# Order of a graph attention kernel at its seams: first flags, masks and constants, weight turns and the last pair's banks

### Which function is being tuned?

```python
def _gat_attention(self_feat, cond_adj, label_bias, Wq, bq, Wk, bk, Wout, bout):
    ng = min(20, N); kv = self_feat[:, :ng]
    qh = (self_feat @ Wq.T + bq).reshape(B, N, H, dh)
    kh = (kv @ Wk.T + bk).reshape(B, ng, H, dh)
    aff = jnp.einsum('bnhd,bmhd->bnhm', qh, kh) * (1.0 / np.sqrt(dh))
    mask = cond_adj[:, :, None, :] > 0
    aff = jnp.where(mask, aff, NEG) + label_bias[:, :, None, :]
    w = jax.nn.softmax(aff, axis=-1)
    out_t = jnp.einsum('bnhm,bmf->bnhf', w, kv)
    return (jnp.einsum('bnhf,hgf->bnhg', out_t, Wout) + bout.reshape(H, F // H)).reshape(B, N, F)

row_zero = v.sum(-1) == 0
q_exp = jnp.where(row_zero[..., None], 0.0, q[:, None, :])
self_feat = jnp.concatenate([v, q_exp], axis=-1) @ W_self.T + b_self
output = self_feat
for d in range(2):
    A = (adj_f if d == 0 else jnp.swapaxes(adj_f, 1, 2))[:, :, :20, :]
    output += _gat_attention(self_feat, A.sum(-1), A @ w_bias + b_bias, ...)   # weights of direction d
out = v + jax.nn.relu(output)
```

### Which lines change?

- VectorE makes the first pair's flags before the last half's values instead of behind them. The second direction's first mask comes ahead of the first direction's, one value later. In the loop's first slots flags stand before the turn of the pair.
- The second pair's row sums are loaded and summed in the last half; the first constants are loaded before value 5 instead of value 7. Clearing of the constants' tiles is split in another way.
- In the first half of the second stage, TensorE does the next sums and the first feature product ahead of the projections.
- ScalarE evicts the late pair's second part of turned weights ahead of the first exponentials.
- The mask turn takes 128 rows instead of 80; the rows beyond 80 are cleared once.
- The last pair turns its weights into banks 0 to 3, both halves in a row. VectorE clips and adds the input in one instruction; ScalarE and GpSimd do neither for this pair.

```diff
--- before.py
+++ after.py
...
@@ -661,9 +661,11 @@
                 sp.wait_ge(pe_feat, C * HALVES)
                 sp.wait_ge(f_low, C * HALVES)
                 v["late_loads"](sp)
+            if last:
+                v["second_rows"](sp)
             for m in range(NK):
                 d, c = m // C, m % C
-                if last and m == NK - 1:
+                if last and m == 5:
                     v["first_constants"](sp)
                 sp.wait_ge(v_turned, NK * n + m + 1)
                 for k in range(NQ):
@@ -748,6 +750,8 @@
             constant_sums(n, 5)
             if not tail:
                 turn_x(blk + 1, n + 2, par)
+            if last:
+                v["early_flags"](dve)
             for m in range(NK):
                 dve.wait_ge(kv_out, 2 * NK * n + NK + m + 1)
@@ -759,12 +763,12 @@
                     constant_sums(n, 6 + m)
                 if last and m == 3:
                     turn_constants(n)
-                if last and m == 4:
+                if last and m == 5:
                     v["early_weights"](dve)
-                if last and m == 5:
-                    v["early_mask"](dve)
+                if last and m == 6:
+                    v["early_mask"](dve, 1)
             if last:
-                v["early_flags"](dve)
+                v["early_mask"](dve, 0)
             else:
                 turn_constants(n)
             if tail and not last:
@@ -934,8 +938,8 @@
                     x_cast(n + 2, par, m)
                 if m == (2 if last else 5):
                     constants_high(n)
-            if tail and not last:
-                v["early_sums"](act)
+            if tail:
+                v["early_sums"](act, 1 if last else 0)
         for j in range(C):
             feature_high(0, 0, j)
@@ -1010,12 +1014,17 @@
                     free(n, par, FEAT_SLOT[jo], first, last)
                     features(n + 1, 1 - par, jo)
+            if first:
+                next_sums()
+                next_features(0)
             pe.wait_ge(f_low, C * (n + 1))
             project(0)
             project(1)
-            next_sums()
+            if not first:
+                next_sums()
             project(2)
-            next_features(0)
+            if not first:
+                next_features(0)
             project(3)
             next_features(1)
             project(4)
@@ -1067,7 +1076,7 @@
     vb = sb("vb", [P, N], F32)
     cn = sb("cn", [P, N], F32)
     m0s = sb("m0s", [P, EDGE, NG], F32)
-    m1r = sb("m1r", [EDGE * NG, N], F32)
+    m1r = sb("m1r", [P, N], F32)
     nzm = sb("nzm", [P, AGES, P], BF16)
     sums = sb("sums", [P, 2], F32)
     nzf = sb("nzf", [P, WIN], F32)
...
@@ -1144,6 +1155,10 @@
     def out_bank(p, b):
         return bank[5 - AGES * PAIRS % 2] if closing(p) and b == 0 else OUT
+
+    def turn_bank(p, b, part):
+
+        return bank[2 * b + part] if closing(p) else TURN
     class Pair:
@@ -1312,22 +1327,27 @@
     def count_and_weigh(dve, g, d):
         R, X = shape_of(d)
         dve.wait_ge(adj_loaded[d], (16, 16 * EDGE)[d] * (g + 1))
-        if d == 1:
-            dve.wait_ge(m_done[0], g + 1)
+        first = isinstance(g, int) and g == 0
+        if d == (0 if first else 1):
+            dve.wait_ge(m_done[1 - d], g + 1)
         elif due(g):
+            if isinstance(g, int) and g == 1:
+                dve.wait_ge(m_done[0], g)
             dve.wait_ge(m_done[1], g)
         nc.vector.tensor_reduce(cn[0:R, 0:X], edges[d][:], AX.X, ALU.add).then_inc(edge_sum, 1)
-        dve.wait_ge(edge_sum, 2 * g + d + 1)
+        place = 2 * g + (1 - d if first else d) + 1
+        dve.wait_ge(edge_sum, place)
         nc.vector.tensor_tensor(edges[d][:].bitcast(F32), edges[d][:],
                                 wb[0:R, :].unsqueeze(1).to_broadcast([R, X, L]), ALU.mult).then_inc(weighed, 1)
     def total_and_mask(dve, g, d):
         R, X = shape_of(d)
-        dve.wait_ge(weighed, 2 * g + d + 1)
+        place = 2 * g + (1 - d if isinstance(g, int) and g == 0 else d) + 1
+        dve.wait_ge(weighed, place)
         nc.vector.tensor_reduce(vb[0:R, 0:X], edges[d][:].bitcast(F32), AX.X, ALU.add).then_inc(bias_sum[d], 1)
         nc.vector.tensor_scalar(cn[0:R, 0:X], cn[0:R, 0:X], 0.0, MASKED, ALU.is_le, ALU.mult).then_inc(masked, 1)
         dve.wait_ge(bias_sum[d], g + 1)
-        dve.wait_ge(masked, 2 * g + d + 1)
+        dve.wait_ge(masked, place)
         if d == 0:
             if due(g):
...
@@ -1347,16 +1367,16 @@
     def early_weights(dve):
         dve.wait_ge(edge_consts, 32)
-        count_and_weigh(dve, 0, 0)
-
-    def early_mask(dve):
-        total_and_mask(dve, 0, 0)
+        count_and_weigh(dve, 0, 1)
+
+    def early_mask(dve, d):
+        if d == 0:
+            count_and_weigh(dve, 0, 0)
+        total_and_mask(dve, 0, d)
     def early_flags(dve):
-        dve.wait_ge(set_once, 3)
+        dve.wait_ge(set_once, 4)
         nonzero_rows(dve, Pair(0, 0))
-        count_and_weigh(dve, 0, 1)
-        total_and_mask(dve, 0, 1)
     def row_sums(act, p):
         act.wait_ge(xs_loaded, 16 * p.n + 16)
@@ -1365,12 +1385,13 @@
         for b in range(2):
             nc.scalar.activation(xs[:, b, :], xs[:, b, :], ACT.Copy, accum_out=sums[:, b:b + 1]).then_inc(summed, 1)
-    def early_sums(act):
-        row_sums(act, Pair(0, 0))
+    def early_sums(act, n):
+        row_sums(act, Pair(0, n))
     def early_clear(pool):
+        pool.memset(m1r[:], 0.0).then_inc(set_once, 1)
         pool.memset(nzm[:], 0.0).then_inc(set_once, 1)
-        pool.wait_ge(set_once, 1)
+        pool.wait_ge(set_once, 2)
         for b in range(2):
             pool.memset(nzm[:, :, ZK * b:ZK * b + 2], 1.0).then_inc(set_once, 1)
@@ -1384,6 +1405,9 @@
         sp.wait_ge(bias_sum[0], 1)
         load_edges(sp, 1, 0)
+
+    def second_rows(sp):
+
         sp.wait_ge(summed, 2)
         load_sum_rows(sp, Pair(0, 1))
@@ -1401,7 +1425,10 @@
             sp.wait_ge(s, 16 * DIRS * C * v["KBLOCKS"])
         def store(p, b):
-            sp.wait_ge(res_ready, 2 * p.n + b + 1)
+            if closing(p):
+                sp.wait_ge(last_ready, b + 1)
+            else:
+                sp.wait_ge(res_ready, 2 * p.n + b + 1)
             sp.dma_start(v["out"][bass.ds(2 * p.n + b, 1)].rearrange("b n f -> (b n) f"),
                          res[:, p.par, b, :]).then_inc(out_stored[p.par], 16)
...
@@ -1508,12 +1535,21 @@
             dve.wait_ge(sum_ready, n + 1)
             nc.vector.reciprocal(rs[:, b, :], sm[:, b, :]).then_inc(rs_ready, 1)
+        def finish_last(p, b):
+
+            dve.wait_ge(out_taken, 2 * p.n + b + 1)
+            dve.wait_ge(xk_loaded[p.par], 16 * (p.half + 1))
+            nc.vector.scalar_tensor_tensor(out=res[:, p.par, b, :], in0=res[:, p.par, b, :], scalar=0.0,
+                                           in1=xk[:, p.par, b, :], op0=ALU.max, op1=ALU.add).then_inc(last_ready, 1)
+
         def take_out(p, b):
             n = 2 * p.n + b
             dve.wait_ge(c_scaled, n + 1)
             dve.wait_ge(pe_out, n + 1)
             nc.vector.tensor_tensor(res[:, p.par, b, :], out_bank(p, b), res[:, p.par, b, :], ALU.add).then_inc(out_taken, 1)
+            if closing(p):
+                finish_last(p, b)
         def slot(t):
             soft, late = t.back(3), t.back(4)
@@ -1533,11 +1569,15 @@
             if t.back(1).real():
                 add_masks(t, 1)
             if nxt.real():
-                if not (isinstance(nxt.k, int) and nxt.n == 0):
+                starting = isinstance(nxt.k, int) and nxt.n < AGES
+                if starting and nxt.n > 0:
+                    nonzero_rows(dve, nxt)
+                if not (starting and nxt.n == 0):
                     dve.wait_ge(rows_loaded[nxt.par], 16 * NQ * (nxt.half + 1))
                     if soft.real():
                         dve.wait_ge(x_low, 2 * soft.n + 2)
                     turn_pair(dve, nxt, range(C))
+                if not starting:
                     nonzero_rows(dve, nxt)
             g = edge_group(t if t.c % 2 == 0 else t.back(1))
             if has_edges(g) and due(g):
@@ -1558,12 +1598,13 @@
     def gpsimd_program(pool):
         pool.wait_ge(v["kv_out"], 4 * DIRS * C * v["KBLOCKS"])
         pool.memset(zc[:, 0].bitcast(F32), 0.0).then_inc(zc_cleared, 1)
-        pool.memset(zc[:, 1:AGES].bitcast(F32), 0.0).then_inc(zc_cleared, 1)
+        pool.memset(zc[:, 1].bitcast(F32), 0.0).then_inc(zc_cleared, 1)
         for s in v["k_stored"]:
             pool.wait_ge(s, 16 * DIRS * C * v["KBLOCKS"])
         for s in v["v_stored"]:
             pool.wait_ge(s, 32 * DIRS * C * v["KBLOCKS"])
         pool.memset(vbd[:], 0.0).then_inc(cleared, 1)
+        pool.memset(zc[:, 2:AGES].bitcast(F32), 0.0).then_inc(zc_cleared, 1)
         def low(p, b):
...
@@ -1652,7 +1693,8 @@
                 act.wait_ge(pe_out, n - 1)
             act.wait_ge((pe_ta, pe_tb)[part], n + 1)
             lo, hi = PARTS[part]
```

(41 more changed lines are left out.)

### What does the profiler show before the change?

One profiled execution on the slowest core, in us unless ns is written; L12 is line 12 of the kernel. 1 busy time (PEld: TensorE's weight loads), 2 busy tenths in 40 slices (PEclk: granted clock), 3 DMA queues, 4 the chain that ended last, 5 costly groups with the idle time before them and its releaser, 6 DMA issues.

```text
span 1794.0 us, 44643 instructions
## 1 busy us (share of the span) xinstructions
PE 1752.1 (98%) x14424; PEld 1587.9 (89%) x14424; DVE 1115.7 (62%) x1809; ACT 945.1 (53%) x1647; POOL 798.6 (45%) x718
## 2 busy tenths in 40 slices
PE   8999999969999999999999999999999999999996
PEld 5899999968888888888888888888888888888885
DVE  2667676866666666666666666666666666666532
ACT  2344444435555555555555555555555555555543
POOL 0545554304444444444444444444444444444454
PEclk9999999979999999999999999999999999999999
DMA  7133334456556464655555656565555656565431
GB/s 209 50 86 87 97 103 116 120 139 168 148 156 182 141 182 146 168 154 156 154 155 154 162 148 173 148 183 153 156 170 146 170 156 160 154 155 161 131 95 64
DMA packets 291516, 258.07 MB, mean 144 GB/s; under 512 B 105968, under 2 KB 221936, under 8 KB 291312
## 3 DMA queue, kind: packets, MB, share of 16 engines
q1 hardware_dynamic: 277920, 244.97, 48.8%
q10 hardware_dynamic: 13392, 10.51, 1.8%
HBM read 199.25 MB, written 56.10 MB: 142 GB/s over the span
## 4 chain that ended last, share of the span: by engine, by line
PE 91%; issue 3%; DVE 2%; DMA 1%; POOL 1%; ACT 1%; SPq 1%; POOLq 0%; ACTq 0%; DVEq 0%
PE bank L1755 31%; PE bank L1774 21%; PE low_banks L1729 10%; PE bank L1795 9%; PE low_banks L974 7%; PE bank L1787 4%; PE bank L974 3%; PE bank L1749 2%; PE bank L488 2%; PE bank L1802 1%; POOL kv_prod L825 1%; PE low_banks L464 1%; DMA stage<-in_L_cond_Wq 0%; DMA v_dram<-kv_vt 0%; DMA xs<-in_x 0%
## 5 line engine op out<-in xcount | busy, mean ns | idle before, releaser
L1755 PE MATMUL bank<-kx,xt_main 128*128 128x160 f32 x4096 | 604.0, 301 | 0.0
L1755 PEld LDWEIGHTS bank<-kx,xt_main 128*128 128x128 f32 x4096 | 580.0, 192 | 2.8
L1596 POOL TENSOR_TENSOR res<-res,xk 128x512 f32<-128x512 f32 x128 | 164.0, 1281 | 441.6 <-ACT res L1635 441.6
L1655 ACT ACTIVATE wtt<-bank 128x384 f32<-128x384 f32 (+1 forms) x256 | 109.8, 429 | 435.1 <-PE bank L1787 435.1
L1490 DVE TENSOR_TENSOR sc<-bank,masks 128x320 f32<-128x320 f32 x256 | 125.8, 491 | 328.4 <-PE bank L1755 326.4
L1642 ACT ACTIVATE kx<-low_banks 128x1920 f32<-128x1920 f32 (+1 forms) x193 | 305.0, 1580 | 40.9 <-PE low_banks L1729 40.9
L1578 POOL TENSOR_TENSOR sc<-sc,mx 128x640 f32<-128x640 f32 x128 | 160.2, 1272 | 303.8 <-DVE mx L1502 303.8
L1774 PE MATMUL bank<-ws_h,xh_main 128*128 128x512 f32 x512 | 220.7, 431 | 3.4 <-DVE res L1516 3.4
L1774 PE MATMUL bank<-ws_l,xh_main 128*128 128x512 f32 x512 | 203.2, 397 | 0.0
L1774 PE MATMUL bank<-ws_h,xl_main 128*128 128x512 f32 x512 | 201.4, 393 | 0.0
L1729 PE MATMUL low_banks<-key_tile,a_rows 32*128 32x160 f32 (+3 forms) x4288 | 199.5, 313 | 1.6 <-ACT kx L1642 0.9
(11 more groups left out here) (144 smaller groups left out, 2935.8 us busy)
## 6 DMA issues: line engine op xcount, KB each, us to landing
rows_main<-in_x SPq DMA_DIRECT2D x256, 128.0 KB, 3.6
xs<-in_x SPq DMA_DIRECT2D x64, 512.0 KB, 4.9
xk<-in_x SPq DMA_DIRECT2D x64, 512.0 KB, 3.9
res<-c_dram SPq DMA_DIRECT2D x64, 512.0 KB, 5.5
out<-res SPq DMA_DIRECT2D x128, 256.0 KB, 3.0
adj<-in_mask_BxSxSx_ik SPq DMA_DIRECT2D x32, 440.0 KB, 5.0
adj<-in_mask_BxSxSx_ik SPq DMA_DIRECT2D x128, 110.0 KB
vbd<-v_dram SPq DMA_DIRECT2D x768, 10.0 KB
```

The lines of the kernel that those rows point to most:

```text
L1596: pool.tensor_tensor(res[:, p.par, b, :], res[:, p.par, b, :], xk[:, p.par, b, :], ALU.add).then_inc(res_ready, 1)
L1755: mm = nc.tensor.matmul(dst, xt[:, j, p.ring + b, :], kx[:, t.par, :, 2 * j:2 * j + 2, w * NG:w * NG + NG] .rearrange("p r c m -> p c r m" ...
```

### How fast was the old version?

| | us |
|---|---|
| time, median of 3 | 1792.34 |
| the profiled execution's own time | 1795.76 |
| its span | 1794.0 |
| TensorE busy, share of the span | 1752.1, 98% |
| VectorE (DVE), ScalarE (ACT), GpSimd (POOL) busy | 1115.7, 945.1, 798.6 |
| TensorE busy in 600 to 1600 (1000 long), granted clock | 998.90, 1.00 |
| TensorE busy in 340 to 360 (20 long), granted clock | 17.41, 0.99 |
| TensorE busy in 360 to 380 (20 long), granted clock | 10.57, 0.67 |
| TensorE busy in 380 to 400 (20 long), granted clock | 16.29, 0.83 |
| TensorE busy in 1760 to 1780 (20 long), granted clock | 15.93, 1.00 |
| TensorE busy in 1780 to 1794 (14 long), granted clock | 5.01, 0.73 |

### What was predicted before the run?

The prediction took the kernel as bound by TensorE, 98% busy, with time to win only where it stands still: flags 6.5, clock 1.5, first half 2 and end 6.5 sum to 16.5 us, so 1776 us, range 1769 to 1785.

### Did it help?

The edit hardly moved the run time (-0.36%).

The changed kernel takes 1787.05 us (median of 22 runs) against 1793.87 us for the kernel before in the same rounds: ratio 0.9964, 95% interval 0.9956 to 0.9972, or about 6.5 us (5.0 to 7.9). The profiled execution has a span of 1786.3 us and TensorE is busy for 1750.2 us of it. The forecast was 16 us faster, 1776 us.

A forecast was written before the change was run, and what follows sets the result against it.

The forecast's parts named there:

- counted at 8 us: Seam between key stage and loop: 6.5 us from the waits for flags and 1.5 us from the granted clock.
- sums and one feature product now stand ahead of the projection that waits 2.3 us: 2 us: First half of the second stage: work moved ahead of the projection that waits for kv_fl gains 2 us.
- I count 6.5 of the 10.0 us: Seam: of TensorE's 10.0 us waiting in three places for DVE's flags, earlier flags, sums and constants win 6.5 us.
- 1.5 us of that back: Seam: granted clock is lower among the pauses, 16 score matmuls take 4.10 us against 2.17 later; 1.5 us returns.
- DVE's mask work would stay: Seam: what stays of the flag waits is DVE's own string of mask work, unchanged in length.
- 6.5 us forecast: End: last pair's turns in four banks, matmuls ending near 1783.2, and one DVE pass of some 0.7 us: together 6.5 us.
- it waits for nobody, so I count it as zero: Steady loop: earlier weight eviction and full 128-row mask turns only move work on engines with slack; counted as zero.
- The fear that the eviction would open a gap of 0.4 us in each slot: Loop: eviction delays the softmax chain, 0.4 us TensorE gap in some 60 slots, 24 us, about 1800 us; chance slower 0.03.

### Why was the prediction wrong?

The forecast was 16 us faster, 1776 us, in a range up to 1785; the kernel became 6.5 us faster, 1787.05 us. **The main cause is that the reordering of the first half costs 4.7 us instead of giving 2, and that the reordering of the seam, counted at 8 us, gives 0.5 us, which cannot be told from nothing (from 2.9 faster to 1.8 slower).** The seam is the passage from the stage that computes the keys to the loop over pairs of batches.

- **The first half (step that failed: "sums and one feature product now stand ahead of the projection that waits 2.3 us: 2 us").** I asked whether the moved work could fill the gap, and not whether its input was there. GpSimd makes the chunk sums (additions over the chunks of the node features) after the last kv_fl (the low part of the key nodes' features), for which the projections wait. So TensorE now waits for the later of two results: 5.13 us in place of 2.31. This part alone made the kernel before 4.7 us slower (ratio 1.0026, 1.0013 to 1.0038), of which its trace shows 3.2 us in this stage; taken out of the changed kernel it brought the whole to 0.9939. With only the product ahead, whose inputs are ready, the wait fell to 0.60 us and the trace shows the stage 2.6 us shorter than before. The order of work on GpSimd decides here. The Trainium skill, page "PSUM — Partial Sum Buffer", section "Engine vs sequencer instructions", says that the queues of ScalarE, VectorE and GpSimd are strict first in, first out, and that TensorE's matmuls start in program order. The trace agrees: additions at 77.20, 78.22 and 79.15 follow the last kv_fl at 76.34, and on TensorE the product that is ready stands behind the sums, which start at 80.06.
- **The seam (steps that failed: "I count 6.5 of the 10.0 us" and "1.5 us of that back" for the clock).** The 10.0 us of waiting for flags did go, as I said. But the seam alone, put into the kernel before, measured 0.9997 (0.9984 to 1.0010). Behind the flags stood loads that SyncE issues in order behind its value stores of 40 KB each: waits for constants rose from 2.2 to 4.9 us, 3.2 us for the key tile appeared, and those for evictions of kx rose from 2.8 to 4.6. In total TensorE's waits there fell only from 15.7 to 13.3 us. The second pair's constants came 8.7 us after the start of their issue, where it had been 3.1: node rows and edges, which had been issued several us earlier, now stood close ahead of them. Counted from the last key matmul, TensorE took them up after 25.3 us and before after 23.95. That the loads ahead held them up is read from the traces, not tested. I had priced a wait at its whole length without asking which result would come next. I had said of the rest only that DVE's mask work would stay; DVE wasn't the one that ended last. The Trainium skill, page "Perfetto Trace Analysis", section "What "DMA-bound" means", names the issuing engine's sequencer as a limit by itself. The trace of the changed kernel agrees: twelve value stores took 5.88 us to issue, directly ahead of the adjacency and key loads.
- **The clock at the seam.** Idle time was left, and the granted clock stayed low: 0.78 and 0.88 in the two 20 us stretches from 360 to 400, where it was 0.67 and 0.83 before, and 16 score matmuls still took 4.01 us against 2.33 later. The 1.5 us did not show. From the last key matmul to the third mask turn, four profiles with the old seam took 80.4 to 84.7 us and four with the new one 79.0 to 84.0. No gain of the clock can be told from that scatter.
- **The end (right, 6.5 us forecast).** Alone it gave 5.7 us (0.9968, 0.9956 to 0.9979), and in the trace of the changed kernel 6.5 us from the last mask turn to the end. Two further profiles, one with the new end alone and one with the old end, had the same lower clock (0.83) from 1760 to 1780 us and differ by 6.1. The values of the last pair end 83.0 us behind the last mask turn, before 88.3, and one VectorE pass of 0.69 us took the place of ScalarE's clip of 0.63 and GpSimd's addition of 1.26.
- **The loop (step that failed: "it waits for nobody, so I count it as zero").** The eviction ahead of the exponentials and the full mask turn alone gave 2.9 us (0.9984, 0.9974 to 0.9995). The list of waits is empty there, but the value matmuls started 1.13 us behind the key matmuls before them and start 1.02 us behind them now: a stall too short to be listed, at one place in each slot. The full turn takes back 0.03 us and the values 0.03 us in each slot, and a net 0.09 us is left in every two slots, 2.5 us over the loop (1260.52 against 1258.02 us from the third mask turn to the last). The two changes were not run apart; that the eviction gives the time is read from the place where it is gained. The fear that the eviction would open a gap of 0.4 us in each slot was wrong in its sign: the first exponential does start later (0.75 us behind the start of the turn, 0.28 before), but the chain behind it has room for that.
- **The sum.** The four parts run alone give -5.7, -2.9, -0.5 and +4.7 us, together -4.4; the whole gave -6.5 (-7.9 to -5.0). Each part has an interval of about 2 us either way, so this is no contradiction, and no gain from their joint action is shown.

What stays open: why the new seam, with 2.4 us less waiting in its profile, shows no gain in the timed runs. Its profile was 3.6 us shorter up to the third mask turn and lost 2.6 us again near the end, in a stretch with a granted clock of 0.83 where it had been 1.00, and one profile can't tell whether the new order has a part in that. A change of the order in which SyncE issues stores and loads was not tried.

### What carries over to other kernels?

Before work is pulled into a gap, look up when its own input is produced, and by which engine behind which other work; work that depends on a later product of the engine that already holds TensorE up makes the gap longer (5.13 us for 2.31). A wait that is taken away is worth its length only down to the next result that comes late: list what else that place needs, and when each was ready, above all loads that stand behind stores in one queue, and how long they take from issue to use (8.7 us for 3.1). On an engine that shows no waits, compare the distance between the same two instructions with what the work between them needs; a net 0.09 us in every two slots made up 2.5 of the 2.9 us.

### What did the runs show that I had not expected?

- A stall of some 0.1 us on TensorE is in no list of waits and shows only as a step between starts: 1.13 against 1.02 us from the key matmuls to the values, and in sum 43.47 against 43.38 us for each two slots.
- A turn with 128 rows and columns costs TensorE 0.03 us more in the distance to the next instruction than one of 80 by 80 (0.20 against 0.17 us).
- The granted clock came down in the widened gap of the first half too: the twelve matmuls of the product behind the 5.13 us wait took 3.14 us, and the twelve of the last product ahead of that gap 1.77. Over 60 to 100 us the granted clock was 1.00 with a wait of 0.60 us there, 0.96 with 2.31 and 0.91 with 5.13.
- The same load of constants took 3.1 us from its issue to its use in one order and 8.7 in the other. With the new order it was issued 4.2 us earlier, counted from the last key matmul, and was used 1.3 us later.
